# Low-rank B times y: from rounded fp32 parts over the whole matmul array to plain fp32 on four 32-column quarters, two rows at a time

## The chip, the cores and the metric

The kernel runs on one core of a Trainium2 chip. The metric is device time in microseconds (us). TensorE (PE in the profile, PEld for its weight loads) does the matrix products, VectorE (DVE) the additions and subtractions, ScalarE (ACT) the copies and roundings, GpSimd (POOL) issues adding DMAs, and SyncE (SP) issues most other DMAs. Each engine runs its own instruction stream in order; semaphores join them.

## The reference

For each of 8 batches with 512 tokens of 2048 features, an adapter number picks a 2048 x 2048 matrix W and a rank-16 pair A, B. The output is a residual layer followed by a low-rank residual on its result:

```
y   = x + x @ W[id].T          # 2048 x 2048, per batch
t   = y @ B[id].T              # rank 16
out = y + t @ A[id].T
```

All is fp32.

## The kernel before

Every batch's product with W (the residual x is taken in by adding the unit matrix to W) is cut into 2 x 2 blocks and done with seven block products, P1 to P7, instead of eight. A block product is done in 8 output rows `j` of 128 features, so a batch has 56 units of work (the batches overlap by one unit). A unit is 8 steps over the contraction; fp32 accuracy comes from splitting: `w_hi` is the rounded weight, `w_lo` the rest, and the x side (`form`) holds a rounded part and a rest. A unit on PE (`product`) is 8 matmuls of 512 columns or 16 of 256 with `w_hi` (lines 1204 and 1212), then 8 of 256 with `w_lo` (line 1217). ACT makes `w_hi` two units ahead, DVE makes `w_lo` one unit ahead.

Units run in a written order (`units_of`), the same on every engine: each engine loops over units `u` of a batch and, at numbers `u` fixed in tables at the top of the file, does the extra work. In the first half of a batch (units 0 to 31) come P1, P4, P5, P6; in the second half each output row j takes three units, P2, P7 and P3, and at P3 the row `y[j]` (128 partitions x 1024: two feature halves of 512 tokens) is complete.

A complete row of y is stored to the output, and goes into the rank-16 product t = B y:

- ACT (`split_y`, `split_b`, table `Y_HI`) rounds the row to `y_hi` and 32 columns of B to `b_parts`, repeated four times to fill 128 columns; DVE (`Y_LO`) makes the rests `y_lo` and the other columns of `b_parts`.
- PE (`times_b`, line 1147, table `BX_AFTER`) then does four matmuls of 512 columns into the PSUM bank `bx`: two feature halves times `y_hi` and `y_lo`. A 128-column weight holds, four times over, 16 columns of rounded B and 16 of its rest, so these four matmuls form all four products of parts.
- Eight rows accumulate in `bx`. The last row's matmuls stand after unit 3 of the next batch. Then `split_t` (ACT at unit 4, DVE at unit 5) makes `t_parts`, and from unit 6 on PE does `times_a` (line 1160), whose result `ta` ACT copies into a y buffer (`copy_ta`) and POOL adds to the output by DMA (`add_out`).

There are two y buffers, used in turn by the rows of y and by the results of `times_a`. The last batch (b = 7) keeps its rows elsewhere and does its low-rank work with functions of its own (`last_times_b` and others), which the change leaves alone but for the layout of `b_raw`.

Of the kernel before, what the change touches and what calls it, by code (L numbers as in the profile page):

```python
# [5 lines left out]
P = 128  # L6
# [11 lines left out]
WSLOTS = 7  # L18

# [12 lines left out]
TA_AFTER = {6: 0, 10: 1, 13: 2, 17: 3, 21: 4, 25: 5, 28: 6, 31: 7}  # L32
TA_COPY = {u + 1: j for u, j in TA_AFTER.items()}
A_HI = {2: 0, 7: 1, 11: 2, 14: 3, 18: 4, 22: 5, 26: 6, 29: 7}
# [3 lines left out]
Y_HI = [{36 + 3 * j: j for j in range(OT - 1)} for _ in range(2)]  # L38
Y_LO = [{u + 1: j for u, j in table.items()} for table in Y_HI]
BX_AFTER = [{38 + 3 * j: j for j in range(OT - 1)}, {38 + 3 * j: j for j in range(OT - 2)}]  # L40
# [48 lines left out]
def place(b, j, kind):  # L89

    return PLACE[b, j, kind]
# [164 lines left out]
def low_rank_chain(nc, ids, xT, wT, bT, aT, outT):  # L256
# [4 lines left out]
    with ctx:  # L261
# [20 lines left out]
        y = [sb(f"y{i}", 2 * TOKENS, f32) for i in range(2)]  # L282
        y_hi, y_lo = sb("y_hi", 2 * TOKENS, f32r), sb("y_lo", 2 * TOKENS, f32r)
        nus = [nu[:, :]] + [y[i][:, 3 * HALF_TOK:4 * HALF_TOK] for i in range(2)]
        b_raw = sb("b_raw", OT * 2 * RANK, f32)
        b_parts = sb("b_parts", 2 * P, f32r)
# [14 lines left out]
        stored = [sem(f"stored{i}") for i in range(2)]  # L301
        added = [sem(f"added{i}") for i in range(2)]
# [11 lines left out]
        y_hi_ready, y_lo_ready = sem("y_hi_ready"), sem("y_lo_ready")  # L314
        b_hi_ready, b_ready = sem("b_hi_ready"), sem("b_ready")
# [61 lines left out]
        def y_of(b, j):  # L377
            return kept_y(j) if isinstance(b, int) and b == LAST else in_four(y[j % 2])
# [12 lines left out]
        def b_all():  # L391
            return b_raw[:, :].rearrange("p (k c r) -> p k c r", k=2 * OT, c=1)
# [24 lines left out]
        def _(sp):  # L417
# [27 lines left out]
            def store(b, j):  # L445

                sp.wait_ge(evicted, EVICTED[place(b, j, "P7")])
                sp.wait_ge(seed_evicted, row_seeded(b, j))
                sp.dma_start(out_pair(b, j), y[j % 2][:, :]).then_inc(stored[j % 2], 16)

            def row(b, prev, more):
# [3 lines left out]
                for u in range(len(ROWS[b])):  # L455
# [64 lines left out]
                    if u == 31:  # L520
                        if prev:
                            sp.wait_ge(b_ready, b * OT)
                        sp.dma_start(b_raw[:, :], bT[bass.ds(this, 1), :, :]
                                     .rearrange("a p n -> p (a n)")).then_inc(b_loaded, 16)
# [30 lines left out]
            for i in range(2):  # L555
                sp.wait_ge(stored[i], 16 * LAST * OT // 2)
                sp.wait_ge(added[i], 16 * LAST * OT // 2)
# [3 lines left out]
        def _(act):  # L561
# [68 lines left out]
            def evict_seeded(g):  # L630

                b, j, kind = UNIT[g]
                act.wait_ge(unit_done, g + 3)
                if kind == "P2" and b < LAST and j >= 2:
                    act.wait_ge(y_lo_ready, b * OT + j - 1)
                    act.wait_ge(stored[j % 2], 16 * (b * 4 + j // 2))
                elif kind == "P2" and 0 < b < LAST:
                    act.wait_ge(added[j % 2], 16 * (b * 4))
                elif kind == "P3" and b == LAST:
                    act.wait_ge(evicted, EVICTED[place(b, j, "P7")])  # L640
                n = 0 if kind == "P2" else 2
                copy(y_of(b, j)[:, n, :], bank(g)).then_inc(seed_evicted, 1)
# [8 lines left out]
            def split_y(b, j):  # L651

                act.wait_ge(evicted, EVICTED[place(b, j, "P7")])
                act.wait_ge(seed_evicted, row_seeded(b, j))
                if not isinstance(b, int) or b * OT + j > 0:
                    act.wait_ge(bx_done, b * OT + j)
                copy(in_four(y_hi), y_of(b, j)).then_inc(y_hi_ready, 1)

            def split_b(b, j):
                if j == 0:  # L660
                    act.wait_ge(b_loaded, b * 16 + 16)
                copy(b_parts[:, :].rearrange("p (k c h r) -> p k c h r", k=2, c=REP, h=2)[:, :, :, 0, :],
                     b_raw[:, j * 2 * RANK:(j + 1) * 2 * RANK].rearrange("p (k c r) -> p k c r", k=2, c=1)
                     .to_broadcast([P, 2, REP, RANK])).then_inc(b_hi_ready, 1)

            def split_t(b):

                act.wait_ge(bx_done, b * OT + OT)
                copy(t_parts[:, :], bx[:, :]).then_inc(t_hi_ready, 1)

# [7 lines left out]
            def copy_ta(b, j):  # L678

                act.wait_ge(ta_done, b * OT + j + 1)  # L680
                if j < 2:
                    act.wait_ge(stored[j % 2], 16 * (b * 4 + 4))
                else:
                    act.wait_ge(added[j % 2], 16 * (b * 4 + j // 2))
                copy(y[j % 2][:, :], ta[:, :]).then_inc(ta_copied, 1)

            def row(b, prev, more):
                first = not prev
                for u in range(len(ROWS[b])):
# [11 lines left out]
                    if prev and u == 1:  # L701
                        split_y(b - 1, OT - 1)
                        split_b(b - 1, OT - 1)
                    if more and u in Y_HI[prev]:
                        split_y(b, Y_HI[prev][u])
                        split_b(b, Y_HI[prev][u])
# [4 lines left out]
                    if prev and u == 4:  # L711
                        split_t(b - 1)
# [110 lines left out]
            for i in range(2):  # L823
                act.wait_ge(added[i], 16 * LAST * OT // 2)
# [5 lines left out]
        def _(pool):  # L830
            def add_out(b, j):

                pool.wait_ge(ta_copied, b * OT + j + 1)
                pool.wait_ge(stored[j % 2], 16 * (b * 4 + j // 2 + 1))
                nc.gpsimd.dma_start(out_pair(b, j), y[j % 2][:, :],  # L835
                                    accum_op=ADD).then_inc(added[j % 2], 16)
# [4 lines left out]
                                    base=0, channel_multiplier=1).then_inc(eye_ready, 1)  # L841
            def adapter(b):
                return pool.value_load(ids[0:1, bass.ds(b, 1)], min_val=0, max_val=ADAPTERS - 1)
# [25 lines left out]
        def _(dve):  # L869
# [32 lines left out]
            def y_home(b, prev, j):  # L902

                if isinstance(b, int) and b == LAST:
                    return
                if j >= 2:
                    dve.wait_ge(y_lo_ready, b * OT + j - 1)
                    dve.wait_ge(stored[j % 2], 16 * (b * 4 + j // 2))
                elif prev:
                    dve.wait_ge(added[j % 2], 16 * (b * 4))  # L910
# [32 lines left out]

            def split_y(b, j):
                dve.wait_ge(y_hi_ready, b * OT + j + 1)
                sub(in_four(y_lo), y_of(b, j), in_four(y_hi)).then_inc(y_lo_ready, 1)

            def split_b(b, j):
                dve.wait_ge(b_hi_ready, b * OT + j + 1)
                parts = b_parts[:, :].rearrange("p (k c h r) -> p k c h r", k=2, c=REP, h=2)  # L950
                sub(parts[:, :, :, 1, :],
                    b_raw[:, j * 2 * RANK:(j + 1) * 2 * RANK].rearrange("p (k c r) -> p k c r", k=2, c=1)
                    .to_broadcast([P, 2, REP, RANK]), parts[:, :, :, 0, :]).then_inc(b_ready, 1)
# [65 lines left out]
            def row(b, prev, more):  # L1019
                first = not prev  # L1020
                for u in range(len(ROWS[b])):
# [3 lines left out]
                    if prev and u == 2:  # L1025
                        split_b(b - 1, OT - 1)
                        split_y(b - 1, OT - 1)
                    if more and u in Y_LO[prev]:
                        split_b(b, Y_LO[prev][u])
                        split_y(b, Y_LO[prev][u])  # L1030
# [19 lines left out]
                    if prev and u == 5:  # L1050
                        split_t(b - 1)
# [86 lines left out]
        def _(pe):  # L1138
            def times_b(b, j, prev):

                if j == 0 and prev:
                    pe.wait_ge(t_ready, b)
                pe.wait_ge(b_ready, b * OT + j + 1)
                pe.wait_ge(y_lo_ready, b * OT + j + 1)
                for h in range(2):
                    for n, part_ in enumerate((y_hi, y_lo)):
                        last = nc.tensor.matmul(bx[:, :], b_parts[:, h * P:(h + 1) * P],  # L1147
                                                part_[:, h * TOKENS:(h + 1) * TOKENS],
                                                start=j == 0 and h == 0 and n == 0,
                                                stop=j == OT - 1 and h == 1 and n == 1)  # L1150
                last.then_inc(bx_done, 1)

# [97 lines left out]
            def row(b, prev, more):  # L1250
                for u in range(len(ROWS[b])):
                    product(START[b] + u)
                    if b > 1 and u == 0:
                        times_b(b - 1, OT - 2, True)
                    if prev and u == 3:
                        times_b(b - 1, OT - 1, True)
                    if more and u in BX_AFTER[prev]:
                        times_b(b, BX_AFTER[prev][u], prev)
# [65 lines left out]
```

## Time and profile before

| | |
|---|---|
| median of 3 runs | 1387.11 us (1386.73 to 1387.32) |
| profiled execution, its own time | 1386.62 us |
| its span, first to last instruction | 1385.0 us |
| PE busy / PEld / DVE / ACT / POOL | 99% / 91% / 92% / 67% / 7% |
| mean granted clock of PE | 0.996 |

Busy time of PE overlaps: a matmul's record lasts until its result has left the array, while the next one has already started. What one matmul costs a busy PE is therefore the distance between starts, not the length of a record.

### The profile page before, as it was taken

The page shows a single profiled execution, that of the slowest core. Times are in us where ns is not written, and L with a number is a line of the kernel's source. Part 1 is how long each engine was busy: PE and PEld are TensorE (multiplying, and loading weights), DVE is VectorE, ACT ScalarE, POOL GpSimd, SP SyncE. Part 2 cuts the span into 40 slices and gives each one's busy share as a digit, 9 for nine tenths or more (in the row PEclk, how much of TensorE's full clock was granted, in tenths as well). Part 3 has the DMA queues.
Part 4 walks back from the last instruction along what each step waited for, and adds up shares of the span by engine and source line. Part 5 has one row for each costly group of instructions (what it writes and reads, how often), then busy time and mean ns, then how long its engine had stood idle before and what let it go on. Part 6 is the DMA issues. An engine that isn't in the chain of part 4 may idle for free.

```text
span 1385.0 us, 25801 instructions
## 1 busy us (share of the span) xinstructions
PE 1369.9 (99%) x8963; PEld 1255.3 (91%) x8963; DVE 1276.2 (92%) x1632; ACT 932.5 (67%) x1415; POOL 98.0 (7%) x116
## 2 busy tenths in 40 slices
PE   8999999999999999999999999999999999999997
PEld 7999988899888998889988999889998899988897
DVE  7899999899998999989999899998999989999885
ACT  6446667677676766776767676676766676776663
POOL 1000001100011000110001100110001100011000
PEclk9999999999999999999999999999999999999998
DMA  9987879998699987999779997899878998789843
GB/s 307 276 265 242 277 247 266 296 288 283 218 305 281 296 267 217 307 289 299 269 203 323 274 307 249 236 302 277 295 248 252 299 289 278 258 249 290 251 150 123
DMA packets 111810, 368.70 MB, mean 266 GB/s; under 512 B 12096, under 2 KB 25408, under 8 KB 111680
## 3 DMA queue, kind: packets, MB, share of 16 engines
q1 hardware_dynamic: 95840, 309.37, 63.4%
q0 software_dynamic: 15552, 56.63, 22.8%
q8 instruction: 72, 1.18, 0.3%
q10 hardware_dynamic: 288, 1.05, 0.2%
q14 instruction: 58, 0.48, 0.1%
HBM read 304.09 MB, written 62.91 MB: 265 GB/s over the span
## 4 chain that ended last, share of the span: by engine, by line
PE 94%; DVE 2%; issue 1%; DMA 1%; ACT 1%; SPq 0%; POOL 0%; POOLq 0%; DVEq 0%; ACTq 0%
PE tb L1204 37%; PE tb L1217 30%; PE tb L1212 21%; PE bx L1147 4%; PE ta L1160 2%; DMA kept<-xT 1%; DVE w_lo L874 1%; DVE w_raw L871 1%; DVE form L874 0%; ACT w_hi L563 0%; PE bx_second L1230 0%; DVE kept L871 0%; DVE kept L874 0%; SPq L419 0%; PE ta L1245 0%
## 5 line engine op out<-in xcount | busy, mean ns | idle before, releaser
L563 ACT ACTIVATE w_hi<-w_raw 128x1024 fp32r<-128x1024 f32 x448 | 474.5, 1059 | 370.6 <-PE tb L1204 226.9
L874 DVE TENSOR_TENSOR w_lo<-w_raw,w_hi 128x1024 fp32r<-128x1024 f32 x448 | 546.3, 1220 | 78.9 <-ACT w_hi L563 77.1
L1204 PE MATMUL tb<-form,w_hi 128*128 128x512 f32 x2240 | 560.2, 392 | 0.0
L1217 PE MATMUL tb<-form,w_lo 128*128 128x256 f32 x3584 | 502.2, 283 | 0.4
L1217 PEld LDWEIGHTS tb<-form,w_lo 128*128 128x128 f32 x3584 | 479.5, 191 | 23.4 <-DVE w_lo L874 1.7
L1204 PEld LDWEIGHTS tb<-form,w_hi 128*128 128x128 f32 x2240 | 407.6, 189 | 78.7 <-DVE nu L871 1.1
L1212 PE MATMUL tb<-form,w_hi 128*128 128x256 f32 x2685 | 351.2, 284 | 3.0 <-DVE form L874 2.3
L1212 PEld LDWEIGHTS tb<-form,w_hi 128*128 128x128 f32 x2685 | 336.9, 192 | 8.6 <-ACT kept L563 2.5
L871 DVE TENSOR_TENSOR w_raw<-w_raw 128x1024 f32<-128x1024 f32 x204 | 248.4, 1218 | 0.0
L853 POOL DMA_DIRECT2D w_raw<-wT x52 | 47.6, 933 | 824.9 <-DVE w_lo L874 821.8
L874 DVE TENSOR_TENSOR form<-kept,form 128x1024 fp32r<-128x1024 f32 (+2 forms) x82 | 91.2, 1114 | 3.4 <-ACT form L563 3.2
L563 ACT ACTIVATE form<-kept 128x1024 fp32r<-128x1024 f32 (+2 forms) x82 | 79.2, 967 | 10.2 <-DVE kept L874 8.1
L835 POOL DMA_DIRECT2D outT<-y x56 | 50.9, 909 | 377.4 <-ACT y L563 369.2
L563 ACT ACTIVATE kept<-tb 128x256 f32<-128x256 f32 x192 | 71.0, 370 | 5.2 <-PE tb L1217 5.2
L563 ACT ACTIVATE y_hi<-y 128x1024 fp32r<-128x1024 f32 x56 | 59.4, 1060 | 18.7 <-PE bx L1147 17.7
L871 DVE TENSOR_TENSOR kept<-tb,kept 128x256 f32<-128x256 f32 (+1 forms) x170 | 71.5, 421 | 0.2
L874 DVE TENSOR_TENSOR y_lo<-y,y_hi 128x1024 fp32r<-128x1024 f32 x56 | 68.2, 1218 | 0.0
L874 DVE TENSOR_TENSOR form<-x_first,form 128x1024 fp32r<-128x1024 f32 (+1 forms) x48 | 58.5, 1219 | 4.2 <-ACT form L563 4.0
L563 ACT ACTIVATE y<-ta 128x1024 f32<-128x1024 f32 x56 | 57.0, 1018 | 1.8
L563 ACT ACTIVATE tb<-kept 128x256 f32<-128x256 f32 x128 | 49.2, 384 | 11.4 <-DVE kept L871 11.4
L871 DVE TENSOR_TENSOR w_raw<-w_raw,eye 128x128 f32<-128x128 f32 x192 | 54.9, 286 | 2.1 <-DMA w_raw<-wT 1.2
L563 ACT ACTIVATE y<-tb 128x256 f32<-128x256 f32 (+1 forms) x114 | 43.3, 380 | 14.6 <-DMA outT<-y 11.7
(57 smaller groups left out, 661.2 us busy)
## 6 DMA issues: line engine op xcount, KB each, us to landing
w_raw<-wT SPq DMA_DIRECT2D x396, 512.0 KB, 5.6
kept<-xT SPq DMA_DIRECT2D x66, 512.0 KB, 6.3
outT<-y SPq DMA_DIRECT2D x56, 512.0 KB, 6.1
outT<-y POOLq DMA_DIRECT2D x56, 512.0 KB, 7.9
w_raw<-wT POOLq DMA_DIRECT2D x52, 512.0 KB, 8.4
x_first<-xT SPq DMA_DIRECT2D x46, 512.0 KB, 6.8
a_raw<-aT SPq DMA_DIRECT2D x56, 128.0 KB, 6.6
outT<-kept SPq DMA_DIRECT2D x16, 256.0 KB, 2.6
```

Of the source, the lines that this page charges most:

```text
L563: return nc.scalar.activation(out, in_, COPY)
L835: nc.gpsimd.dma_start(out_pair(b, j), y[j % 2][:, :], accum_op=ADD).then_inc(added[j % 2], 16)
L853: nc.gpsimd.dma_start(raw_of(g)[:, :], wT[bass.ds(who, 1), kh, oh, j, :, :] .rearrange("a p n -> p (a n)"), accum_op=ADD).then_inc(w_summe ...
L871: return nc.vector.tensor_tensor(out, a, b, ADD)
L874: return nc.vector.tensor_tensor(out, a, b, SUB)
L1147: last = nc.tensor.matmul(bx[:, :], b_parts[:, h * P:(h + 1) * P], part_[:, h * TOKENS:(h + 1) * TOKENS], start=j == 0 and h == 0 and n == ...
L1160: last = nc.tensor.matmul(ta[:, h * TOKENS:(h + 1) * TOKENS], a_parts[:, h * P:(h + 1) * P], t_parts[:, :], start=True, stop=True)
L1204: last = nc.tensor.matmul(pair_bank(g), weights, form[f][:, k * TOKENS:(k + 1) * TOKENS], start=begins, stop=False, skip_group_check=True)
L1212: last = nc.tensor.matmul(bank(g), weights, form[f][:, at(2 * k + n)], start=begins and n == 0, stop=False, skip_group_check=True)
L1217: last = nc.tensor.matmul(bank(g), w_lo[g % 2][:, k * P:(k + 1) * P], form[f][:, at(2 * k)], start=False, stop=k == KT - 1, skip_group_che ...
```

## The change

The product B y is done with the plain fp32 numbers, without splitting. Two rows of y are taken together. Their 2 x 2 feature halves go to the four 32-column quarters of the matmul array: quarter q has 32 columns of B as weights (16 columns, each held twice) and streams one feature half of one row, 512 columns, into partitions 32q to 32q+31 of `bx`. The splits of y and B are gone. After four pairs the four quarters of `bx` hold partial sums. ACT copies them to SBUF (`gather_t`, unit 4 of the next batch), and one fp32 matmul with a matrix of zeros and ones (`fold`, made by POOL at the start) adds them (`sum_t`, after unit 4). `split_t` moves to unit 6 on ACT and DVE, the first `times_a` to after unit 7. There are four y buffers, and `b_raw` is twice as wide.

```diff
-Y_HI = [{36 + 3 * j: j for j in range(OT - 1)} for _ in range(2)]
-Y_LO = [{u + 1: j for u, j in table.items()} for table in Y_HI]
-BX_AFTER = [{38 + 3 * j: j for j in range(OT - 1)}, {38 + 3 * j: j for j in range(OT - 2)}]
+BX_AFTER = {39: 0, 45: 1, 51: 2}
...
-            def split_y(b, j):
-
-                act.wait_ge(evicted, EVICTED[place(b, j, "P7")])
-                act.wait_ge(seed_evicted, row_seeded(b, j))
-                if not isinstance(b, int) or b * OT + j > 0:
-                    act.wait_ge(bx_done, b * OT + j)
-                copy(in_four(y_hi), y_of(b, j)).then_inc(y_hi_ready, 1)
...
             def split_t(b):
 
-                act.wait_ge(bx_done, b * OT + OT)
+                act.wait_ge(t_summed, b + 1)
                 copy(t_parts[:, :], bx[:, :]).then_inc(t_hi_ready, 1)
+
+            def gather_t(b):
+
+                act.wait_ge(bx_done, (b + 1) * OT // 2)
+                act.wait_ge(stored[1], 16 * (b * 2 + 2))
+                copy(t_apart(), bx[:, :]).then_inc(t_gathered, 1)
...
                     if prev and u == 4:
+                        gather_t(b - 1)
+                    if prev and u == 6:
                         split_t(b - 1)
...
-            def times_b(b, j, prev):
-
-                if j == 0 and prev:
-                    pe.wait_ge(t_ready, b)
-                pe.wait_ge(b_ready, b * OT + j + 1)
-                pe.wait_ge(y_lo_ready, b * OT + j + 1)
-                for h in range(2):
-                    for n, part_ in enumerate((y_hi, y_lo)):
-                        last = nc.tensor.matmul(bx[:, :], b_parts[:, h * P:(h + 1) * P],
-                                                part_[:, h * TOKENS:(h + 1) * TOKENS],
-                                                start=j == 0 and h == 0 and n == 0,
-                                                stop=j == OT - 1 and h == 1 and n == 1)
+            def times_b(b, pair, prev):
+
+                if pair == 0:
+                    if prev:
+                        pe.wait_ge(t_ready, b)
+                    pe.wait_ge(b_loaded, 16 * (b + 1))
+                pe.wait_ge(evicted, EVICTED[place(b, 2 * pair + 1, "P7")])
+                pe.wait_ge(seed_evicted, row_seeded(b, 2 * pair + 1))
+                for q in range(4):
+                    j, h = 2 * pair + q // 2, q % 2
+                    last = nc.tensor.matmul(bx[32 * q:32 * q + 32, :], b_raw[:, (2 * j + h) * 32:(2 * j + h + 1) * 32],
+                                            y[j % YSLOTS][:, h * TOKENS:(h + 1) * TOKENS],
+                                            start=pair == 0, stop=pair == OT // 2 - 1)
                 last.then_inc(bx_done, 1)
+
+            def sum_t(b):
+
+                if b == 0:
+                    pe.wait_ge(fold_ready, 5)
+                pe.wait_ge(t_gathered, b + 1)
+                nc.tensor.matmul(bx[:, :], fold[:, :], t_apart(), start=True, stop=True).then_inc(t_summed, 1)
...
-                    if b > 1 and u == 0:
-                        times_b(b - 1, OT - 2, True)
-                    if prev and u == 3:
-                        times_b(b - 1, OT - 1, True)
-                    if more and u in BX_AFTER[prev]:
-                        times_b(b, BX_AFTER[prev][u], prev)
+                    if prev and u == 2:
+                        times_b(b - 1, OT // 2 - 1, True)
+                    if prev and u == 4:
+                        sum_t(b - 1)
+                    if more and u in BX_AFTER:
+                        times_b(b, BX_AFTER[u], prev)
```

The order of the instructions on PE in the second half of batch 1, before: each row of y has its four matmuls into `bx` (`y_hi`, `y_lo` are the parts of the row, `b_parts` those of B; `tb` rows are the units).

```order
L1217 MATMUL tb<-form,w_lo 128x256 x8
L1147 MATMUL bx<-y_hi,b_parts 128x512
L1147 MATMUL bx<-y_lo,b_parts 128x512
L1147 MATMUL bx<-y_hi,b_parts 128x512
L1147 MATMUL bx<-y_lo,b_parts 128x512
L1212 MATMUL tb<-form,w_hi 128x256 x16
L1217 MATMUL tb<-form,w_lo 128x256 x8
L1212 MATMUL tb<-form,w_hi 128x256 x16
L1217 MATMUL tb<-form,w_lo 128x256 x8
L1204 MATMUL tb<-form,w_hi 128x512 x8
L1217 MATMUL tb<-form,w_lo 128x256 x8
L1147 MATMUL bx<-y_hi,b_parts 128x512
```

The same place now (line numbers are those of the changed kernel, `b_raw` is the plain B, `y` the plain rows):

```order
L1206 MATMUL tb<-form,w_lo 128x256 x8
L1130 MATMUL bx<-y,b_raw 32x512 x4
L1201 MATMUL tb<-form,w_hi 128x256 x16
L1206 MATMUL tb<-form,w_lo 128x256 x8
L1193 MATMUL tb<-form,w_hi 128x512 x8
```

Four matmuls that write 32 partitions each stand once in six units, where four that write 128 partitions stood once in three.

On PE at the turn from batch 1 to batch 2, before, the last row's matmuls and the first `times_a` (`ta`):

```order
L1217 MATMUL tb<-form,w_lo 128x256 x8
L1147 MATMUL bx<-y_hi,b_parts 128x512
L1147 MATMUL bx<-y_lo,b_parts 128x512
L1147 MATMUL bx<-y_hi,b_parts 128x512
L1147 MATMUL bx<-y_lo,b_parts 128x512
L1204 MATMUL tb<-form,w_hi 128x512 x8
L1217 MATMUL tb<-form,w_lo 128x256 x8
L1204 MATMUL tb<-form,w_hi 128x512 x8
L1217 MATMUL tb<-form,w_lo 128x256 x8
L1204 MATMUL tb<-form,w_hi 128x512 x8
L1217 MATMUL tb<-form,w_lo 128x256 x8
L1160 MATMUL ta<-t_parts,a_parts 128x512 x2
```

The same place now:

```order
L1130 MATMUL bx<-y,b_raw 32x512 x4
L1193 MATMUL tb<-form,w_hi 128x512 x8
L1206 MATMUL tb<-form,w_lo 128x256 x8
L1193 MATMUL tb<-form,w_hi 128x512 x8
L1206 MATMUL tb<-form,w_lo 128x256 x8
L1140 MATMUL bx<-y,fold 128x512
L1193 MATMUL tb<-form,w_hi 128x512 x8
L1206 MATMUL tb<-form,w_lo 128x256 x8
L1193 MATMUL tb<-form,w_hi 128x512 x8
L1206 MATMUL tb<-form,w_lo 128x256 x8
L1193 MATMUL tb<-form,w_hi 128x512 x8
L1206 MATMUL tb<-form,w_lo 128x256 x8
```

The last pair stands one unit earlier (after unit 2), the summing matmul two units behind it, and the first `ta` one unit later than before.

On ACT at the same turn, before, the rounding of t (`t_parts<-bx`) stands in the step of unit 4:

```order
L563 ACTIVATE tb<-tb 128x512
L563 ACTIVATE t_parts<-bx 128x512
L563 ACTIVATE form<-kept 128x4x256
L563 ACTIVATE w_hi<-w_raw 128x1024
L563 ACTIVATE kept<-tb 128x256
```

Now the copy of the quarters (`y<-bx`) has that place, and the rounding comes two units later:

```order
L564 ACTIVATE tb<-tb 128x512
L564 ACTIVATE y<-bx 128x512
L564 ACTIVATE form<-kept 128x4x256
L564 ACTIVATE w_hi<-w_raw 128x1024
L564 ACTIVATE kept<-tb 128x256
L564 ACTIVATE w_hi<-w_raw 128x1024
L602 ACTIVATE tb<-tb 128x512
L564 ACTIVATE kept<-tb 128x256
L564 ACTIVATE t_parts<-bx 128x512
```

One copy of 128 x 512 out of PSUM is added for each batch but the last.

## Rows read from the trace of the kernel before

**Rows 1.** The page's part 1: busy us, share of the span, instructions.
```profile
PE 1369.9 (99%) x8963; PEld 1255.3 (91%) x8963; DVE 1276.2 (92%) x1632; ACT 932.5 (67%) x1415; POOL 98.0 (7%) x116
```
**Rows 2.** The page's part 4: the chain that ended last, by engine and line.
```profile
PE 94%; DVE 2%; issue 1%; DMA 1%; ACT 1%; SPq 0%; POOL 0%; POOLq 0%; DVEq 0%; ACTq 0%
PE tb L1204 37%; PE tb L1217 30%; PE tb L1212 21%; PE bx L1147 4%; PE ta L1160 2%; DMA kept<-xT 1%; DVE w_lo L874 1%; DVE w_raw L871 1%; DVE form L874 0%; ACT w_hi L563 0%; PE bx_second L1230 0%; DVE kept L871 0%; DVE kept L874 0%; SPq L419 0%; PE ta L1245 0%
```
**Rows 3.** Busy time by stretch: second half of batch 1, first half of batch 2.
```profile
core 0: us, PE busy (x) PEld busy (x) DVE busy (x) ACT busy (x) POOL busy (x), PEclk, DMA share, GB/s
303.00:374.00 71.00, 71.00 (x480) 65.64 (x479) 69.53 (x92) 48.82 (x78) 0.87 (x1) 1.00 0.81 265
374.00:470.00 96.00, 96.00 (x583) 85.82 (x582) 87.44 (x112) 68.43 (x104) 11.40 (x13) 1.00 0.96 281
```
**Rows 4.** Who waited for whom, on PE: us in total, times, longest us.
```profile
PE tb L1212 <- DVE form L874: 2.3, 1, 2.3
PE tb L1277 <- DVE t_parts L1115: 1.7, 1, 1.7
PE ta L1245 <- DVE t_parts L874: 1.6, 1, 1.6
```
**Rows 5.** Timeline of PE, batch 1: start us, us, engine, line, operation, count.
```profile
300.28 1.11 PE L1217 MATMUL tb<-form,w_lo 128*128 128x256 f32 x8
301.23 0.40 PE L1147 MATMUL bx<-y_hi,b_parts 128*128 128x512 f32 x1
301.46 0.40 PE L1147 MATMUL bx<-y_lo,b_parts 128*128 128x512 f32 x1
301.70 0.39 PE L1147 MATMUL bx<-y_hi,b_parts 128*128 128x512 f32 x1
301.93 0.40 PE L1147 MATMUL bx<-y_lo,b_parts 128*128 128x512 f32 x1
302.16 2.07 PE L1212 MATMUL tb<-form,w_hi 128*128 128x256 f32 x16
```
**Rows 6.** Line 1147 over the whole run: duration ns min/median/max, first and last start.
```profile
L1147 PEld LDWEIGHTS bx<-y_hi,b_parts x112: 188/189/192, 127.8 to 1213.7; 128*128 128x128 f32 x112
L1147 PE MATMUL bx<-y_hi,b_parts x112: 389/396/404, 127.9 to 1213.9; 128*128 128x512 f32 x112
L1147 PE MATMUL bx<-y_lo,b_parts x112: 392/395/398, 128.1 to 1214.2; 128*128 128x512 f32 x112
```
**Rows 7.** Instruction groups by form: busy us, mean ns of one | idle before.
```profile
L874 DVE TENSOR_TENSOR y_lo<-y,y_hi 128x1024 fp32r<-128x1024 f32 x56 | 68.2, 1218 | 0.0
L563 ACT ACTIVATE y_hi<-y 128x1024 fp32r<-128x1024 f32 x56 | 59.4, 1060 | 18.7 <-PE bx L1147 17.7 <-DVE y L874 0.9
L563 ACT ACTIVATE b_parts<-b_raw 128x128 fp32r<-128x128 f32 x56 | 16.5, 294 | 0.0
L874 DVE TENSOR_TENSOR b_parts<-b_raw,b_parts 128x128 fp32r<-128x128 f32 x56 | 15.9, 284 | 0.0
L563 ACT ACTIVATE t_parts<-bx 128x512 fp32r<-128x512 f32 x7 | 4.2, 597 | 1.1 <-PE bx L1147 1.1
```
**Rows 8.** Timeline at the turn from batch 1 to batch 2.
```profile
367.46 0.40 PE L1147 MATMUL bx<-y_hi,b_parts 128*128 128x512 f32 x1
...
368.39 1.98 PE L1204 MATMUL tb<-form,w_hi 128*128 128x512 f32 x8
368.59 0.60 ACT L563 ACTIVATE t_parts<-bx 128x512 fp32r<-128x512 f32 x1 [0.17 <-PE bx L1147]
...
371.17 2.00 PE L1204 MATMUL tb<-form,w_hi 128*128 128x512 f32 x8
...
373.43 1.39 DVE L874 TENSOR_TENSOR t_parts<-bx,t_parts 32x512 fp32r<-32x512 f32 x2
...
373.96 2.00 PE L1204 MATMUL tb<-form,w_hi 128*128 128x512 f32 x8
374.17 0.58 ACT L601 ACTIVATE tb<-tb 128x512 f32<-128x512 f32 x1
374.69 0.36 ACT L563 ACTIVATE kept<-tb 128x256 f32<-128x256 f32 x1
...
376.75 0.63 PE L1160 MATMUL ta<-t_parts,a_parts 128*128 128x512 f32 x2
```

## What the trace lets one expect

> **What bounds the kernel now.** I read the page's first part, then the chain of waits, then single stretches. The first part names PE: 99% busy, with DVE close behind at 92% [rows 1]. Busy PE time proves little, since records overlap, so the chain comes next: 94% of the end is PE's own work, and 4% of the span (some 55 us) is the line with B times y [rows 2]. The longest of PE's waits are three single ones of 1.6 to 2.3 us, 5.6 us together [rows 4]. In the stretch where most of the B work lies, 303 to 374 us, PE is busy 71.00 of 71.00 us at a granted clock of 1.00, the 2.4 GHz level; DVE is busy 69.53 us there, so it is nearly a second bound [rows 3]. The reader should see: whatever is added to or taken from PE's queue goes one to one into the time, as long as DVE gets no more work.
>
> **What is removed on PE.** The price of a matmul is the distance between starts. The four matmuls of a row begin at 301.23, and the unit behind them at 302.16 [rows 5]: 0.93 us, 0.2325 us each. There are 112 + 112 of them [rows 6], so 56 rows x 0.93 = 52.1 us, which fits the 4% of the chain.
>
> **What is removed elsewhere.** DVE loses 68.2 + 15.9 = 84 us, ACT 59.4 + 16.5 = 76 us [rows 7]. ACT gets 7 copies of 128 x 512 at about 0.6 us, 4 us [rows 7]. I count none of it: PE does not wait for either engine in these stretches [rows 3, 4]. It only makes sure that DVE does not become the bound when PE gets shorter: per pair of rows DVE loses 2 x (1.22 + 0.28) = 3.0 us, more than PE can.
>
> **What is added on PE: 28 pairs and 7 sums.** Seven batches have four pairs each. No row shows a plain fp32 matmul, nor two matmuls side by side, so the price of a pair is bounded from both sides.
>
> How much one quarter streams: at least one pass of 512 columns (0.23 us [rows 5]), at most what the kernel itself does now for an fp32 product, all four products of a rounded part and a rest, 4 x 0.23 = 0.93 us. I take four passes: the nearest row to "fp32 times fp32" is this group of four products.
>
> How much of it is side by side: four quarters at once, or one after the other. So a pair costs from 0.23 us (one pass, at once) to 16 x 0.2325 = 3.72 us (four passes, in turn). I take "at once", 0.93 us, since each quarter has columns, an input stream and output partitions of its own; nothing in the program joins them. It is the least certain step here.
>
> What the turn costs: a full-width matmul stands before and behind each pair. A record of line 1147 lasts 0.395 us [rows 6], its successor starts after 0.2325 us, so the last 0.16 us of a matmul normally lies beside the next. If the array has to run empty when its division changes, this is lost on the way in and on the way out: 0.32 us for each pair; if not, 0. I take 0.32. The four weight loads (0.19 us each at 128 columns [rows 6]) I hide behind the preceding unit, as they are now; uncovered, the first would add 0.19 us.
>
> The rule that speaks against the change is in the Trainium skill, TensorEngine Tiling (Array Packing), Key Properties: changing the tiling mode drains the engine. No run so far shows it; by it the 0.32 us is owed, without it the sum would be 9 us better.
>
> A sum matmul has the full width and 512 columns: four passes 0.93 us, one pass 0.23. I take 0.93.
>
> The sum: 28 x (0.93 + 0.32) = 35.0, plus 7 x 0.93 = 6.5, together 41.5; against 52.1 it is 10.6 us less. By the bounds alone: 28 x 0.23 + 7 x 0.23 = 8.1 us, 44 less, and 28 x (3.72 + 0.32) + 6.5 = 119.6, 67.5 more.
>
> **What is moved.** At the turn of a batch the first `ta` moves from behind unit 6 to behind unit 7, so it has to be fed one unit (2.8 us) later. Before, ACT rounded t 0.2 us after the last matmul of line 1147, DVE finished at 374.82, and `ta` began at 376.75, with 1.9 us to spare [rows 8]. Now the copy of the quarters has the old place of the rounding, 0.2 us into unit 4, and is done some 2 us before the sum at the end of unit 4 needs it. The rounding comes about 1 us into unit 6 (which began at 373.96), behind the copies that ended at 375.05, and needs 0.6 us; DVE's 1.39 us then end some 3 us into unit 6, over 2 us before `ta` [rows 8]. New waits thus stand where nothing is late: behind PE's wait for the copy stands unit 5, which would pay 7 times any delay. The price if ACT is a whole microsecond late is 7 us; I take nothing. The wider load of B (once a batch, from 128 to 256 KB) goes at unit 31 on SP's queue, eight units ahead of its use, where DMA is busy 0.81 [rows 3]. Four y buffers instead of two take away ACT's wait for a store, which nobody on PE waits for. The `fold` matrix is made by POOL in the first microseconds and used after the first batch. All nothing.
>
> The profiled execution took 1386.62 us, 1.62 more than its span, and the median of the runs lies 0.49 above it. So 1386.6 - 10.6 = 1376.0 in its terms, **1376.5 us** as a median. With the turn at 0 it is 1367.5.
>
> **Rivals.**
> First, quarters that start in order (slower). If the passes of a quarter are separate instructions, and an instruction cannot begin before the one ahead of it has begun, then a quarter starts only with the last piece of the quarter before: only the last piece of one and the first of the next run together. With four pieces a quarter that is 13 x 0.2325 = 3.02 us a pair, with two pieces of two passes 5 x 0.465 = 2.33. With the turn: 28 x 2.65 + 6.5 = 80.7, or 28 x 3.34 + 6.5 = 100.0: 28.6 or 47.9 us more, 1415.7 or 1435 (1406.7 with two pieces and no turn). For it: matmuls start strictly in program order in every row of the trace [rows 5]. Against it: there they share all columns, so nothing could be seen of quarters. It decides as soon as a pair takes over (52.1 - 6.5)/28 = 1.63 us. The Trainium skill, TensorE: Matmul & The Clock Gate, Part 3, The mechanism, states such a strict order of starts; by it this rival is right if a quarter is more than one instruction. Rows 5 agree so far as they go.
>
> Second, the quarters are not at once at all, and the change does not do what it says: 28 x 4.04 + 6.5, the upper bound, 1454.5; without the turn 1445.6. For it: nothing in this trace has ever run two matmuls beside each other.
>
> Third, no change: quarters at once, but a turn of 0.6 to 0.8 us (both drains and an uncovered weight load or two) makes a pair 1.53 to 1.73 us, 1384.3 to 1389.9.
>
> Fourth, a quarter streams once: 28 x (0.23 + 0.32) + 1.6 = 17, or 35 less, 1352.
>
> **How the numbers follow.** At once 0.50 (own range 1366 to 1384), quarters in order 0.23, not at once 0.16, no change 0.08, one pass 0.03. The range reaches from the forecast's own lower end over no change to the dearer form of the first rival: 1364 to 1436 leaves out about 0.2. What a measurement of this kernel can tell from no change is about 0.2%, 2.8 us. Faster: 0.50 + 0.03, less 0.02 for a pair just under 1.6 us, 0.51. Same 0.09. Slower: 0.23 + 0.16 and a little for a dear turn, 0.40.
>
> **What will show it.** The four starts of a pair: within a few hundredths of a microsecond if at once, a piece apart if in order, 0.9 us apart if in turn. The distance from the first quarter's start to the next unit's: 1.1 to 1.3 us for the forecast, 2.3 to 3.3 for the first rival, near 4 for the second. The number of matmul records for a quarter tells how many pieces it has. The gap between the unit before a pair and the first quarter is the turn. DVE's busy time should fall by about 84 us and ACT's by about 72 without any gain from that; PE's waits should stay those of the start and the end, and the sum should start right behind unit 4. The granted clock should stay 1.00 in the second half of a batch. I am wrong if the pair takes more than 1.63 us, or if PE waits for the copy or for `t_parts` at the turn of a batch.

## The result and the profile after

The changed kernel takes 1372.76 us (median of 4 runs, 1371.81 to 1373.74), the kernel before 1387.21 beside it: a ratio of 0.9896, interval 0.9884 to 0.9908, 14.4 us less. The forecast was 1376.5 us, 10.6 less, with quarters at once as the mechanism.

The first part of the page, to be laid beside [rows 1]: PE is as full as before, DVE has lost 68 us of busy time and ACT 66 (84 and 72 were forecast from mean durations; neighbouring records of DVE overlap by some 0.1 us, so busy time falls by less).

```profile
PE 1355.6 (99%) x8977; PEld 1222.0 (89%) x8977; DVE 1208.1 (88%) x1520; ACT 866.0 (63%) x1310; POOL 99.4 (7%) x121
```

In the chain that ended last, B times y has gone from 4% [rows 2] to 2% (line 1130), and the summing matmul (line 1140) rounds to nothing:

```profile
PE tb L1193 38%; PE tb L1206 30%; PE tb L1201 22%; PE bx L1130 2%; PE ta L1149 2%; DMA kept<-xT 1%; DVE form L872 0%; PE bx L1140 0%; DVE w_lo L872 0%; DVE w_raw L869 0%; PE bx_second L1219 0%; DVE kept L869 0%; ACT w_hi L564 0%; DVE kept L872 0%; SPq L420 0%
```

In the stretch of [rows 3], PE is still busy throughout at clock 1.00; DVE now has 8 us of slack in 71 where it had 1.5 (columns as there):

```profile
303.00:374.00 71.00, 71.00 (x485) 62.30 (x483) 62.98 (x82) 42.48 (x69) 1.54 (x2) 1.00 0.83 274
```

One pair on PE's timeline, in batch 1 (start us, us, line, operation, count), against [rows 5]:

```profile
298.96 1.12 PE L1206 MATMUL tb<-form,w_lo 128*128 128x256 f32 x8
299.91 2.08 PE L1201 MATMUL tb<-form,w_hi 128*128 128x256 f32 x16
301.83 1.12 PE L1206 MATMUL tb<-form,w_lo 128*128 128x256 f32 x8
302.88 1.07 PE L1130 MATMUL bx<-y,b_raw 128*32 128x512 f32 x8
303.88 2.18 PE L1201 MATMUL tb<-form,w_hi 128*128 128x256 f32 x16
305.89 1.12 PE L1206 MATMUL tb<-form,w_lo 128*128 128x256 f32 x8
```

Four matmuls of the program are eight records. Ordinarily the block behind an eight-matmul `w_lo` block starts 0.95 us after it (298.96 to 299.91) and 16 matmuls take 1.92 (299.91 to 301.83). Here the first quarter starts 1.05 after, the next unit 1.00 after that, and its 16 matmuls take 2.01. So a pair costs 0.10 + 1.00 + 0.09 = 1.19 us of PE. The weight loads (PEld) of an ordinary unit begin 0.12 us ahead of its first matmul (299.79 against 299.91); those of the quarters begin with the first quarter, at 302.88, and those of the next unit only at 303.87:

```profile
299.79 1.99 PEld L1201 LDWEIGHTS tb<-form,w_hi 128*128 128x128 f32 x16
302.88 0.16 PEld L1130 LDWEIGHTS bx<-y,b_raw 128*32 128x32 f32 x8
303.87 1.97 PEld L1201 LDWEIGHTS tb<-form,w_hi 128*128 128x128 f32 x16 [0.84 <-issue]
```

Line 1130 seen through two narrow windows (302.7 to 303.0 and 303.6 to 303.95; duration ns, first and last start us) shows that the quarters run side by side: four records start together, the other four 0.4 us later, again together.

```profile
L1130 PE MATMUL bx<-y,b_raw x4: 617/617/617, 302.9 to 302.9; 128*32 128x512 f32 x4
...
L1130 PE MATMUL bx<-y,b_raw x4: 592/592/593, 303.3 to 303.4; 128*32 128x512 f32 x4
```

The turn of the batch, against [rows 8]: the copy of the quarters is long done when the sum starts right behind unit 4; `ta` finds `t_parts` ready, 1.9 us ahead (373.03 + 1.39 = 374.42 against 376.30). The sum is two records and costs 0.46 up to the next unit and 0.39 in it (its first eight matmuls take 2.24 us instead of 1.85): 0.85.

```profile
365.00 0.58 ACT L564 ACTIVATE y<-bx 128x512 f32<-128x512 f32 x1
366.11 1.11 PE L1206 MATMUL tb<-form,w_lo 128*128 128x256 f32 x8
...
367.06 1.02 PE L1140 MATMUL bx<-y,fold 128*128 128x512 f32 x2
367.52 2.40 PE L1193 MATMUL tb<-form,w_hi 128*128 128x512 f32 x8
369.76 1.11 PE L1206 MATMUL tb<-form,w_lo 128*128 128x256 f32 x8
...
373.03 1.39 DVE L872 TENSOR_TENSOR t_parts<-bx,t_parts 32x512 fp32r<-32x512 f32 x2
...
376.30 0.63 PE L1149 MATMUL ta<-t_parts,a_parts 128*128 128x512 f32 x2
```

Both traces hold the same 448 units, so the starts of their `w_lo` blocks can be subtracted unit by unit. In the first 10 units the profiled run of after loses 1.5 us, which the second trace of the same kernel does not (below); then six batches gain 1.92 us each and the first 2.80, together 14.3, which is the difference of the medians. In a middle batch: eight rows gone, -7.29; four pairs, +4.76; the sum, +0.86; and -0.24 ahead of unit 52, where the step between blocks was 3.04 us before instead of 2.80, without any work of B in it.

### The profile page after: what moved, and what is told of

It is laid out like the page before. It is cut to its first block, busy times and chain, and to the rows that moved or that the text cites. A ratio compares the mean times of both kernels' runs of the same rounds, so it can differ in the third digit from the quotient of the medians.

```text
span 1372.1 us, 25546 instructions
## 1 busy us (share of the span) xinstructions
PE 1355.6 (99%) x8977; PEld 1222.0 (89%) x8977; DVE 1208.1 (88%) x1520; ACT 866.0 (63%) x1310; POOL 99.4 (7%) x121
## 3 DMA queue, kind: packets, MB, share of 16 engines
q10 hardware_dynamic: 288, 1.05, 0.2%
## 4 chain that ended last, share of the span: by engine, by line
PE 95%; DVE 2%; issue 1%; DMA 1%; SPq 0%; ACT 0%; POOL 0%; POOLq 0%; DVEq 0%; ACTq 0%
PE tb L1193 38%; PE tb L1206 30%; PE tb L1201 22%; PE bx L1130 2%; PE ta L1149 2%; DMA kept<-xT 1%; DVE form L872 0%; PE bx L1140 0%; DVE w_lo L872 0%; DVE w_raw L869 0%; PE bx_second L1219 0%; DVE kept L869 0%; ACT w_hi L564 0%; DVE kept L872 0%; SPq L420 0%
## 5 line engine op out<-in xcount | busy, mean ns | idle before, releaser
L564 ACT ACTIVATE form<-x_first 128x1024 fp32r<-128x1024 f32 x48 | 50.4, 1051 | 1.6 <-DMA x_first<-xT 1.6
L872 DVE TENSOR_TENSOR kept<-kept 128x1024 f32<-128x1024 f32 x32 | 39.0, 1220 | 1.5 <-DMA kept<-xT 1.3
```

The costliest lines, as they stand in the source:

```text
L564: return nc.scalar.activation(out, in_, COPY)
L872: return nc.vector.tensor_tensor(out, a, b, SUB)
```

## Experiments

Where a wait or a unit is compared, it is against the first trace of the changed kernel. That kernel was timed again beside the last two experiments:

> The changed kernel itself, on the same chip as the two other runs of this call, so that differences of 2 to 5 us can be read: 1372 to 1373 us, and unit by unit the same as in its first trace but for the first 40 us.

1372.66 us (1372.05 to 1373.08), 0.9904 of the kernel before (0.9887 to 0.9920). No batch differs by more than 0.02 us from the first trace; the first 10 units are 1.7 us faster. So differences by batch can be read to a few hundredths, those of the start not at all.

**All quarters in the same columns.**

```diff
+                    at_q = q if b == 0 and pair == 0 else 0
-                    last = nc.tensor.matmul(bx[32 * q:32 * q + 32, :], b_raw[...],
+                    last = nc.tensor.matmul(bx[32 * at_q:32 * at_q + 32, :], b_raw[...],
...
-                                            start=pair == 0, stop=pair == OT // 2 - 1)
+                                            start=pair == 0 and (b == 0 or q == 0),
+                                            stop=at_q > 0 or (pair == OT // 2 - 1 and q == 3))
```

> All matmuls of a pair but those of the very first pair go to quarter 0 instead of to four quarters: the same instructions, the same plain fp32, the same places in the order. The partial sums then lie in one quarter, and the summing matmul adds stale numbers from the other three, so the output is not the reference's. My theory: the change gains because four quarters stream at once, each in two pieces of about 0.43 us. In one quarter the eight pieces must follow each other: 8 x 0.43 + 0.34 = 3.8 us a pair instead of 1.19, 2.6 us x 27 = 70 us more than the changed kernel, about 1443 us. Rival: the gain comes from plain fp32 with narrow weights being cheap by itself (short weight loads, no splitting), whichever quarter it is in: about 1373 us, no change.

One run: 1441.71 us. The pair in the timeline:

```profile
307.95 1.12 PE L1208 MATMUL tb<-form,w_lo 128*128 128x256 f32 x8
309.00 3.62 PE L1131 MATMUL bx<-y,b_raw 128*32 128x512 f32 x8
312.55 2.18 PE L1203 MATMUL tb<-form,w_hi 128*128 128x256 f32 x16
```

Eight pieces take 3.55 us instead of 1.00, 0.44 us each; unit by unit each pair is 2.55 to 2.58 us dearer. Plain fp32 with narrow weights is not cheap by itself; the four column groups are what makes it cheap. Since pieces of one quarter follow each other, the four that start together in the changed kernel belong to four different quarters.

**One full-width matmul in place of four quarters.**

```diff
-                    last = nc.tensor.matmul(bx[32 * q:32 * q + 32, :], b_raw[:, (2 * j + h) * 32:...],
+                    if q < 3:
+                        continue
+                    last = nc.tensor.matmul(bx[:, :], b_raw[:, pair * P:(pair + 1) * P],
```

> Each pair of four quarters is replaced by one plain fp32 matmul of 512 columns over the full 128 columns of the array; three quarters of B times y are left out. If the four quarters stream entirely side by side, the streaming time stays the same and only the turns between full width and quarters go. My theory: a pair costs 1.19 us, a full-width fp32 matmul 0.85 (as the summing matmul now), so the turn is 0.34 us: 28 x 0.34 = 9.5 us less than the changed kernel, about 1363 us. Rival: there is no turn, the extra over 0.85 is what four quarters lose to each other on their input or output: then dropping three quarters gives the same number here, but in e3 nothing is saved. Second rival: fp32 passes themselves cost 1.19 when they stand between units: 1373 us.

1363.90 us (0.9835 of the kernel before, 0.9820 to 0.9850); each pair is 0.33 us cheaper than with quarters.

```profile
300.09 1.02 PE L1132 MATMUL bx<-y,b_raw 128*128 128x512 f32 x2
300.55 2.47 PE L1203 MATMUL tb<-form,w_hi 128*128 128x256 f32 x16
302.86 1.12 PE L1208 MATMUL tb<-form,w_lo 128*128 128x256 f32 x8
```

0.46 to the next unit and 2.31 for its 16 matmuls instead of 1.92: 0.85 us, as the sum. So 0.85 is what a plain fp32 matmul of 512 columns costs, four of them in quarters cost no more than 1.19, and the 0.34 between is the turn or the quarters' loss to each other; the next run (e3 in the expectation above) tells these apart.

**Two pairs together.**

```diff
-BX_AFTER = {39: 0, 45: 1, 51: 2}
+BX_AFTER = {43: 0}
...
-                for q in range(4):
+                for n in range(8):
+                    q, pair = n % 4, 2 * four + n // 4
...
```

> Two pairs stand together: rows 0 to 3 after unit 43 and rows 4 to 7 after unit 2 of the next batch, eight quarter matmuls each time, 14 groups instead of 28. Nothing else changes; four y buffers suffice. My theory: the turn of 0.34 us is paid once for a group: 14 x 0.34 = 4.8 us less than the changed kernel, about 1368 us, with a group at 2.05 us. Rival: the extra is not a turn but what quarters lose to each other, paid by every quarter: 1373 us, a group at 2.4 us. Second rival: ACT now waits about 2 us for the group before it can empty the bank of row 4 (unit 43), falls behind with the rounded weights, and PE waits: 7 x 1 us or more, 1375 us and up.

The waits of the other engines for a pair become waits for a group. 1372.79 us (0.9900, 0.9885 to 0.9915). The group of eight costs 2.05 us, just as my theory had it (from the `w_lo` block of unit 43 to that of unit 44 it is 4.85 us instead of 2.80), so the turn is real and is paid once for a group. Yet the time stands still. The waits on PE say why (who waited for whom, us in total, times, longest):

```profile
PE tb L1194 <- DVE nu L869: 3.0, 6, 0.7
```

```profile
335.52 1.12 PE L1207 MATMUL tb<-form,w_lo 128*128 128x256 f32 x8
337.37 2.11 PE L1194 MATMUL tb<-form,w_hi 128*128 128x512 f32 x8 [0.74 <-DVE nu L869]
```

In unit 52 PE waits until DVE has freed a bank. In the changed kernel a pair stands just ahead of this unit, and covers DVE's lateness. All that the saved turns gave (2 x 0.33 a batch) went into this wait: from the second to the sixth of the six batches unit 52 comes 0.73 us later than without it, in the first of them 1.0. Neither my theory nor its rivals had it. In batch 0, which has no such wait, another one took the gain; it is shown at the second run with groups of eight.

**DVE's work put back.**

```diff
+            def work_again(b, j, g):
+                dve.wait_ge(seed_evicted, row_seeded(b, j))
+                dve.wait_ge(unit_done, g + 1)
+                dve.wait_ge(w_lo_ready, g)
+                sub(in_four(w_lo[g % 2]), y_of(b, j), y_of(b, j)).then_inc(again, 1)
+                dve.wait_ge(again, b * OT + j + 1)
...
```

> The changed kernel with DVE's work put back: a subtraction of 128 x 1024 for each complete row of y in the place of the old split (56 in all, 1.2 us each, 68 us of DVE time), written into the buffer that DVE overwrites next. Nothing on PE or ACT changes. My theory: the unit-by-unit difference between the two traces shows about 2 us that no matmul accounts for; PE waited 0.17 us for DVE in unit 52 of each batch and about 1 us in the second half of batch 0, since DVE was late with emptying banks. With the work back these waits return: 1.5 to 2.5 us more than the changed kernel, about 1375 us. Rival: DVE's relief is worth nothing, as my prediction had it: 1373 us, and the rest of the gain lies in PE's own matmuls.

1379.47 us (0.9949, 0.9935 to 0.9962): 6.7 us more than the changed kernel, three times what I had expected. Six batches take 1.12 us more each, 0.78 in unit 52 and 0.35 in unit 54, the first 0.29:

```profile
337.99 1.06 PE L1145 MATMUL bx<-y,b_raw 128*32 128x512 f32 x8
339.77 2.11 PE L1208 MATMUL tb<-form,w_hi 128*128 128x512 f32 x8 [0.71 <-DVE nu L872]
```

The work was put back without the small one on B and with waits of its own (of DVE for PE and for itself, of ACT for DVE), so it is not exactly the old load. Its wait for PE is not what makes unit 52 late: in batch 1 DVE stands idle 0.44 us ahead of the added work at 311.31, but it is idle again, waiting for ACT, at 314.27 and 324.00, before it falls behind. So with the shorter PE queue about the old DVE work is no longer covered: about half the gain needs DVE's relief. ACT's work was left out here as in the changed kernel; no run puts it back.

**Without the summing matmul.**

```diff
-                nc.tensor.matmul(bx[:, :], fold[:, :], t_apart(), start=True, stop=True).then_inc(t_summed, 1)
+                pe.sem_inc(t_summed, 1)
```

> The changed kernel without the summing matmul: the quarters of t are rounded and used without being added, so the output is not the reference's; ACT's copy of the quarters and all waits stay. My theory: the summing matmul costs 0.85 us in each of 7 batches, all of it on PE's path: 6.0 us less than the changed kernel, about 1367 us. Rival: the seven sums stand where PE has time to spare, or the wait for ACT's copy is what costs: 1372 to 1373 us.

1365.54 us (0.9844, 0.9828 to 0.9861). The stretch behind unit 4 is 0.86 us shorter in every batch, 6.0 us in all, and behind the first 10 units nothing else moves. By the medians it is 7.1 to 7.2 us less than the changed kernel; the 1.1 us beyond the seven sums are not explained. The sum is paid in full, the copy ahead of it is free.

**Groups of eight, two subtractions of DVE one unit later.**

```diff
-                    if more and u in (38, 50):
-                        piece = int(u == 50)
+                    if more and u in (38, 51):
+                        piece = int(u == 51)
```

> Groups of eight as in the run before, and DVE's two subtractions of the x side that stood in the step of unit 50 (2.4 us) go to the step of unit 51. My theory: a group of eight does cost 2.05 us instead of 2 x 1.19, but in unit 52 of each batch PE then waited 0.7 us for DVE, which had these two subtractions ahead of the addition that frees the bank; the pair after unit 51 used to cover that. With them moved the wait goes and the saved turns show: 14 x 0.33 = 4.6 us less than the changed kernel, about 1368 us. Rival: DVE is late for another reason or later by the same amount (its whole load in this stretch is too high), the wait moves to unit 54 or to the turn of the batch: about 1373 us.

1371.54 us (0.9892, 0.9876 to 0.9909), 0.13 to 0.15 us a batch better than the changed kernel, nothing in the first batch. The rival was right: unit 52 no longer waits, but unit 54 does, 0.52 us longer, of which the profile shows half as a wait:

```profile
341.85 1.12 PE L1207 MATMUL tb<-form,w_lo 128*128 128x256 f32 x8
343.23 2.11 PE L1194 MATMUL tb<-form,w_hi 128*128 128x512 f32 x8 [0.26 <-DVE nu L869]
```

In the first batch PE waits ahead of the group itself. The rows of y come one unit later there, so the last unit of row 3 is unit 43, and the group, which waits for all four of its rows at once, must wait until ACT has written that row:

```profile
142.31 1.92 PE L1131 MATMUL bx<-y,b_raw 128*32 128x512 f32 x16 [0.56 <-ACT y L564]
```

Against a group that finds its rows ready this is 0.62 us, nearly what the two saved turns give. All three kernels with groups of eight have this wait.

**The two subtractions apart.** Of these two, the first stays in the step of unit 51, the second goes behind the addition that frees the bank in unit 53:

```diff
                         split_form(3, piece, x_raw[A22])
+                    if more and u in (38, 53):
+                        piece = int(u == 53)
                         dve.wait_ge(x_hi_ready, x_hi_op(b, "hi6", piece))
...
-                        if u == 51:
+                        if u == 53:
                             sp.wait_ge(x_op_done, x_op(b, "lo6", 1))
```

> Groups of eight; of DVE's two subtractions of the x side at unit 50 one goes to the step of unit 51, the other to that of unit 53 (behind the addition that frees the bank), and the two loads that wait for it move from unit 51 to 53 on SP's queue. My theory: the wait of 0.7 us in unit 52, and of 0.5 us in unit 54 in the run before, is DVE being 1.2 us late at one place; one subtraction at each place leaves it in time, and the saved turns show: 7 x 0.66 = 4.6 us less than the changed kernel, about 1368 us. Rival: DVE has no slack anywhere between unit 50 and the turn of the batch; the wait moves on again, about 1371.5 us.

1368.30 us (1367.09 to 1368.89), 0.9870 of the kernel before (0.9854 to 0.9887), against 1372.66 for the changed kernel on the same chip: 4.4 us less. Each batch but the first gains 0.65 to 0.67 us, two turns, and PE's list of waits holds no row on `nu` any more; the first batch has the wait for row 3 of the run before. This is the fastest of the versions that still compute the whole result.

**Only the first two pairs together.**

```diff
-BX_AFTER = {39: 0, 45: 1, 51: 2}
+BX_AFTER = {43: (0, 1), 51: (2,)}
```

> Only the first two pairs of a batch stand together, after unit 43; the third stays after unit 51, where it covers DVE's lateness, the fourth after unit 2. Nothing of DVE is moved. My theory: one turn less in each batch and no new wait, 7 x 0.31 = 2.2 us less than the changed kernel, about 1370.5 us. Rival: ACT's wait for the doubled group makes itself felt: 1372.5 us or more.

1370.68 us (0.9890, 0.9874 to 0.9907), 2.0 us less than the changed kernel; 0.31 to 0.34 us a batch. One turn is saved and nothing given back, since the pair ahead of unit 52 stays. The first batch gains as much as the others: here each pair waits for its own rows alone, and row 3 is written while the first pair runs.

## Why the prediction was right

**The quarters run at once.** This was called the least certain step, and it held: four records together, then four more. The same matmuls in one column group cost 2.57 us a pair more. The first rival would have put at most two pieces side by side, if a quarter's two pieces are issued one behind the other. The trace does not show the order of issue; it shows all first pieces starting before any second piece, so the rival's 2.33 us a pair did not come, although a quarter is two pieces as the rival supposed. The Trainium skill states that matmuls start in program order (TensorE: Matmul & The Clock Gate, Part 3, The mechanism). Whether these eight did, the trace cannot say. The second rival, quarters in turn, is what the first experiment brought about: 1441.7 us.

**Four passes.** A full-width fp32 matmul costs 0.85 us, against 0.93 taken; the fourth rival's single pass is out. That it is four passes is not shown: the trace has two records.

**The turn.** I took 0.32 us from the tail of a record; 0.33 to 0.34 was measured in three ways (pair less full width, group of eight, first two pairs together). But it is not made up as I thought, 0.16 us on the way in and 0.16 on the way out: it is 0.10 us ahead of the first quarter, 0.09 in the next unit, and 0.15 in the group. So the size was right partly by luck. Nor was the array seen to run empty: by the records, whose ends are modelled, the first quarter starts 0.07 us before the last `w_lo` matmul ends (302.88 against 301.83 + 1.12 = 302.95), and the next unit 0.07 before the last quarter does (303.88 against 302.88 + 1.07 = 303.95). What is seen on both sides is weight loads that begin with their matmuls instead of 0.12 us ahead. No run tells apart an array that has to empty and weights that cannot be loaded ahead. The Trainium skill's rule that a change of tiling mode drains the engine (TensorEngine Tiling (Array Packing), Key Properties) fits in so far as a turn does cost something, here 0.34 us.

**The sum over PE** was 41.5 us added and 52.1 removed. Measured: 28 x 1.19 + 7 x 0.86 = 39.3 added, and 7 x 7.29 = 51.0 removed. That is 11.7 less, close to 10.6. The whole kernel gained 14.4; the other 2.6 us come from the next step.

**The step that was mis-sized** is "What is removed elsewhere ... I count none of it". It was worth 2.6 us beside PE's own sum: 0.24 us ahead of unit 52 in six batches, and some 1.1 us in the first batch (2.80 - 1.92 + 0.24). I read "PE 71.00 of 71.00 us busy" as no wait, although I had written that records overlap; a wait shorter than the 0.16 us tail of a record shows nowhere in PE's busy time, and of a longer one only the rest. Ahead of unit 52 the next block started 1.09 us after the `w_lo` block instead of 0.95, just inside that tail; the other 0.10 us were lost within the unit. The wait ahead of unit 52 was in the trace of before, among the waits of the weight loads:

```profile
PEld tb L1204 <- DVE nu L871: 1.1, 6, 0.2
```

Six waits, one for a batch, on the addition that frees the bank. In the first batch three waits of the kernel before are gone, in units 38 and 44 and in unit 3 of the next batch. They cost 0.38, 0.26 and 0.39 us by the starts of the blocks, 1.0 of the 1.1:

```profile
126.83 1.01 PEld L1217 LDWEIGHTS tb<-form,w_lo 128*128 128x128 f32 x8 [0.32 <-DVE w_lo L874]
144.39 1.98 PEld L1212 LDWEIGHTS tb<-form,w_hi 128*128 128x128 f32 x16 [0.20 <-ACT tb L563]
197.15 1.01 PEld L1217 LDWEIGHTS tb<-form,w_lo 128*128 128x128 f32 x8 [0.54 <-DVE w_lo L874]
```

Two are waits for DVE's `w_lo`, which had `y_lo` ahead of it. The third is a wait for ACT, which had itself waited 2.60 us for a store of y and then rounded a row:

```profile
140.34 0.38 ACT L563 ACTIVATE y<-tb 128x256 f32<-128x256 f32 x1 [2.60 <-DMA outT<-y]
```

With DVE's work put back only the first of the three returns (0.29 us), so the relief of DVE alone is not shown to give the other two. On the whole 6.7 us are lost in that run, not 2 to 3: the relief also had to make room for a shorter PE queue. My remark that DVE's loss of work keeps it from becoming the bound was right, but its price, what the change would have been without it, was not worked out; that run gives it, 1379.47 us against 1386.64 for the kernel before beside it, 7.2 us less.

**What was moved** cost nothing, as forecast: no wait at the sum, and `ta` with 1.9 us to spare. Only the remark that nobody on PE waits for ACT's wait for a store was wrong in the first batch, where that wait stands ahead of the 0.26 us lost in unit 44.

What stays open: what the 0.15 us of the turn inside the group is, which of the two causes named there makes the rest of it, and how the first batch's 1.1 us divide between DVE's relief, ACT's and the four buffers. Neither ACT's work put back nor four buffers in the kernel before were tried.

## What to carry to other kernels

When a product fills only 32 columns of weights, four of them in the four column groups cost little more than one matmul of full width (1.19 against 0.85 us here). Put several such fours together, since each change between full width and quarters cost the same with four or eight matmuls inside; but look what the group then has to wait for. Before counting an off-path engine's relief as nothing, look at the waits of the weight loads, not at matmul busy time, and ask which short piece of work on the full engine covers another's lateness; moving it can give back all that was saved. A saving that does not show up is best looked for by subtracting the starts of the same unit in two traces.

## What the runs showed of the hardware

A plain fp32 matmul is recorded as two matmuls and two weight loads, and costs 0.85 us for 512 columns at clock 1.00, where a rounded one costs 0.23. Eight weight loads of 32 columns took 0.16 us together (108 ns each, overlapping); they began with the first matmul of the group, at 302.88, those of the second pieces thus some 0.4 us ahead of their own matmuls. Eight pieces took 3.55 us in one column group and 1.00 in four. Four quarters at once lost at most 0.15 us to each other, and eight of them in a row cost 2.05 us and not 2 x 1.19: a second four adds 0.86 us, within 0.01 of a full-width matmul's price.
